# Attention scores of the output stage: one contraction over three parts of 32 rows, with the parts split a stage earlier and loaded from memory

## The edit

The queries and the landmark keys are split in the pseudo-inverse stage, by GpSimd, and stored in memory as high and low parts, the landmark keys ahead of the keys' chunks and the queries in 24 chunks behind the loads of the key parts. The output stage loads them as 3 x 32 rows (high, high, low of the queries against high, low, high of the landmark keys), the queries of each tile by three transfers, and makes the scores of a head by one product with a contraction over 96 rows and 128 columns, eight a tile. The query splits of GpSimd and the landmark key splits of VectorE in the output stage are gone. VectorE waits for the stored landmark keys before it writes the tile that held them.

```diff
--- before.py
+++ after.py
@@ -1101,6 +1101,7 @@
         k_hi = sb("k_hi", [P, 2, GRP], F32R)
         ql_hi = k_hi[:, :, :].rearrange("p s n -> p (s n)")[:, 0:NGR * LM].rearrange("p (n m) -> p n m", n=NGR)
         k_lo, ql_lo = k.k1.bitcast(F32R), k.q_l[:, :, :].bitcast(F32R)
+        q_lo, kl_hi, kl_lo = k.q1.bitcast(F32R), ql_hi, k.k_l.bitcast(F32R)
         dve_step, cleared, k_l_ready, ones_ready = sem("dve_step"), sem("cleared"), sem("k_l_ready"), sem("ones_ready")
         scores_done, shifted, exped, a_ready = sem("scores_done"), sem("shifted"), sem("exped"), sem("a_ready")
         at_done, at_copied, col_ready, col_t = sem("at_done"), sem("at_copied"), sem("col_ready"), sem("col_t")
@@ -1112,10 +1113,19 @@
         first_landed = sem("first_landed")
         ql_split, ql_stored, k_split, k_stored = (
             sem("ql_split"), sem("ql_stored"), sem("k_split"), [sem("k_stored0"), sem("k_stored1")])
+        kl_split, kl_stored = sem("kl_split"), sem("kl_stored")
         k_dram = [k.k1_parts[l].bitcast(F32).rearrange("(n p) s -> p n s", p=P) for l in range(2)]
         ql_dram = [k.ql_parts[l].bitcast(F32).rearrange("(n p) m -> p n m", p=P) for l in range(2)]
+        kl_dram = [k.kl_parts[l].bitcast(F32).rearrange("(n p) m -> p n m", p=P) for l in range(2)]
+        q_dram = [k.q1_parts[l].bitcast(F32).rearrange("(n p) s -> p n s", p=P) for l in range(2)]
         NS = SEQ // GRP
         z_t = k.z_t
+
+        def chunks(eng, of):
+
+            for n in turns(eng, NGR, 1):
+                for c in range(NS):
+                    yield n, c, NS * (NGR * of + n) + c
 
         def flat(t, n):
             return t[:, n, :, :].rearrange("p h m -> p (h m)")
@@ -1126,15 +1136,19 @@
                 sp.wait_ge(ql_split, 2)
                 for l, part in enumerate((ql_hi.bitcast(F32), k.q_l[:, :, :])):
                     sp.dma_start(ql_dram[l], part).then_inc(ql_stored, 16)
-                for n in turns(sp, NGR, 1):
-                    for c in range(NS):
+                sp.wait_ge(kl_split, 2)
+                for l, part in enumerate((kl_hi.bitcast(F32), k.k_l)):
+                    sp.dma_start(kl_dram[l], part).then_inc(kl_stored, 16)
+                for of, (whole, dram) in enumerate(((k.k1, k_dram), (k.q1, q_dram))):
+                    for n, c, g in chunks(sp, of):
                         s, cols = c % 2, slice(c * GRP, (c + 1) * GRP)
-                        sp.wait_ge(k_split, 2 * (NS * n + c) + 2)
-                        for l, part in enumerate((k_hi[:, s:s + 1, :].bitcast(F32), k.k1[:, bass.ds(n, 1), cols])):
-                            sp.dma_start(k_dram[l][:, bass.ds(n, 1), cols], part).then_inc(k_stored[s], 16)
+                        sp.wait_ge(k_split, 2 * g + 2)
+                        for l, part in enumerate((k_hi[:, s:s + 1, :].bitcast(F32), whole[:, bass.ds(n, 1), cols])):
+                            sp.dma_start(dram[l][:, bass.ds(n, 1), cols], part).then_inc(k_stored[s], 16)
                 sp.wait_ge(ql_stored, 32)
+                sp.wait_ge(kl_stored, 32)
                 for s in range(2):
-                    sp.wait_ge(k_stored[s], 32 * (NGR * NS // 2))
+                    sp.wait_ge(k_stored[s], 2 * 32 * (NGR * NS // 2))
 
             @block.gpsimd
             def _(pool):
@@ -1146,22 +1160,31 @@
                 pool.wait_ge(ql_split, 1)
                 nc.gpsimd.tensor_tensor(ql_lo, k.q_l[:, :, :], ql_hi.bitcast(F32), ALU.subtract).then_inc(ql_split, 1)
                 pool.wait_ge(ql_stored, 32)
-                for n in turns(pool, NGR, 1):
-                    for c in range(NS):
+                pool.wait_ge(k_l_ready, 1)
+                nc.gpsimd.tensor_copy(kl_hi, k.k_l).then_inc(kl_split, 1)
+                pool.wait_ge(kl_split, 1)
+                nc.gpsimd.tensor_tensor(kl_lo, k.k_l, kl_hi.bitcast(F32), ALU.subtract).then_inc(kl_split, 1)
+                pool.wait_ge(kl_stored, 32)
+
+                def split(of, whole, low):
+
+                    for n, c, g in chunks(pool, of):
                         s, cols = c % 2, slice(c * GRP, (c + 1) * GRP)
-                        keys = k.k1[:, bass.ds(n, 1), cols]
-
-                        wait_apart(pool, k.spare, (k_stored[s], 32 * (NS // 2 * n + c // 2)))
-                        nc.gpsimd.tensor_copy(k_hi[:, s:s + 1, :], keys).then_inc(k_split, 1)
-                        wait_apart(pool, k.spare, (k_split, 2 * (NS * n + c) + 1))
-                        nc.gpsimd.tensor_tensor(k_lo[:, bass.ds(n, 1), cols], keys, k_hi[:, s:s + 1, :].bitcast(F32),
+                        rows = whole[:, bass.ds(n, 1), cols]
+
+                        wait_apart(pool, k.spare, (k_stored[s], 32 * (NS // 2 * (NGR * of + n) + c // 2)))
+                        nc.gpsimd.tensor_copy(k_hi[:, s:s + 1, :], rows).then_inc(k_split, 1)
+                        wait_apart(pool, k.spare, (k_split, 2 * g + 1))
+                        nc.gpsimd.tensor_tensor(low[:, bass.ds(n, 1), cols], rows, k_hi[:, s:s + 1, :].bitcast(F32),
                                                 ALU.subtract).then_inc(k_split, 1)
 
+                split(0, k.k1, k_lo)
                 for s in range(2):
                     pool.wait_ge(k_stored[s], 32 * (NGR * NS // 2))
                 load_query_parts(k, pool, 0, first_landed)
                 for h in range(HC):
                     load_key_parts(k, pool, 0, h, first_landed)
+                split(1, k.q1, q_lo)
                 pool.wait_ge(first_landed, 16 * PARTS * (1 + HC))
 
             @block.vector
@@ -1208,6 +1231,7 @@
                 nc.vector.reciprocal(row[:, 3:4], row[:, 2:3]).then_inc(scale_ready, 1)
                 dve.wait_ge(scale_cast, 1)
                 link(nc.vector.tensor_copy(inv[:, :], banks[:, 5, 0:1]))
+                dve.wait_ge(kl_stored, 32)
                 for n in range(NGR):
                     nc.vector.tensor_scalar(flat(z_t, n), flat(a, n), inv[:, 0:1], None, ALU.mult).then_inc(zt_ready, 1)
                 with dve.Fori(0, NI) as i:
@@ -1598,8 +1622,8 @@
     nc, banks = k.nc, k.banks
     ctx, sb, sem = stage(k, "out1")
     with ctx:
-        q_hi, q_lo = sb("q_hi", [P, 2, CH, P], F32R), sb("q_lo", [P, 2, CH, P], F32R)
-        kl_hi, kl_lo = sb("kl_hi", [P, NGR, HC * LM], F32R), sb("kl_lo", [P, NGR, HC * LM], F32R)
+        ROWS = PARTS * DH
+        q_w, kl_w = sb("q_w", [ROWS, 2, HEADS, P], F32R), sb("kl_w", [ROWS, NGR * HC, LM], F32R)
         probs = k.z_t[:, :, :, :].rearrange("p (s j) h m -> p s (j h) m", s=2)
         probs_t = sb("probs_t", [P, 2, HEADS, P])
         neg_max = sb("neg_max", [P, 2, HEADS])
@@ -1615,8 +1639,9 @@
         junk = sb("junk", [P, D])
         y_w = sb("y_w", [P, 2, D])
         score = sb("score", [P, 1])
-        w_landed, kl_split, staged, s_done, max_ready, exp_done = (
-            sem("w_landed"), sem("kl_split"), sem("staged"), sem("s_done"), sem("max_ready"), sem("exp_done"))
+        w_landed, kl_landed, s_done, max_ready, exp_done = (
+            sem("w_landed"), sem("kl_landed"), sem("s_done"), sem("max_ready"), sem("exp_done"))
+        q_landed = [sem("q_landed0"), sem("q_landed1")]
         tr_v, tr_a, copied_v, copied_a, pv_done = (
             sem("tr_v"), sem("tr_a"), sem("copied_v"), sem("copied_a"), sem("pv_done"))
         inv_ready, normed, conv_added, ot_done, ot_copied = (
@@ -1659,21 +1684,27 @@
         with stage_block(k, "out1") as block:
             @block.sync
             def _(sp):
+                def load_queries(s, par, b):
+
+                    for part, l in enumerate(Q_PARTS):
+                        sp.dma_start(q_w[part:ROWS:PARTS, par, :, :].bitcast(F32),
+                                     k.q1_parts[l, b * D:(b + 1) * D, bass.ds((s - b * TB) * P, P)].rearrange("(h d) m -> d h m", d=DH).bitcast(F32)
+                                     ).then_inc(q_landed[par], 16)
+
+                load_queries(0, 0, 0)
+                for part, l in enumerate(K_PARTS):
+                    sp.dma_start(kl_w[part:ROWS:PARTS, :, :].bitcast(F32),
+                                 k.kl_parts[l].rearrange("(h d) m -> d h m", d=DH).bitcast(F32)).then_inc(kl_landed, 16)
                 sp.dma_start(pool_w[:, :], k.pool_w.rearrange("d o -> o d").to_broadcast([P, D])).then_inc(w_landed, 16)
                 sp.dma_start(pool_b[:, :], k.pool_b.rearrange("(o d) -> o d", o=1).to_broadcast([P, 1])).then_inc(w_landed, 16)
                 sp.wait_ge(w_landed, 32)
+                for s, par, b in steps(sp):
+                    if tile(s, -1):
+                        wait(sp, s_done, s)
+                        load_queries(s + 1, 1 - par, batch(s, -1, b))
 
             @block.gpsimd
             def _(pool):
-                def stage_q(s, par, b):
-
-                    q = k.q1[:, b * CH:(b + 1) * CH, bass.ds((s - b * TB) * P, P)]
-                    wait(pool, s_done, s - 1)
-                    nc.gpsimd.tensor_copy(q_hi[:, par, :, :], q).then_inc(staged, 1)
```

(32 more changed lines are left out.)

## The computation

```python
q = to_heads(q) * SCALE
k = to_heads(k)
v = to_heads(v)
l = n // M                                    # n = 2304 tokens, M = 128 landmarks
q_l = q.reshape(b, HEADS, M, l, DH).mean(3)
k_l = k.reshape(b, HEADS, M, l, DH).mean(3)
attn1 = jax.nn.softmax(jnp.einsum('bhnd,bhmd->bhnm', q, k_l), -1)
attn2 = jax.nn.softmax(jnp.einsum('bhid,bhjd->bhij', q_l, k_l), -1)
attn3 = jax.nn.softmax(jnp.einsum('bhmd,bhnd->bhmn', q_l, k), -1)
out = attn1 @ _moore_penrose_pinv(attn2) @ (attn3 @ v)
```

## The kernel as it stood

| | before |
|---|---|
| time, median of 3 runs | 1510.83 us (1510.35 to 1511.84) |
| profiled execution: its own time, its span | 1513.73 us, 1512.2 us |
| busy in the span: TensorE, VectorE, ScalarE, GpSimd | 1357.2, 995.8, 735.5, 368.1 us |
| pseudo-inverse stage | 514 to 657.6 us |
| stage of landmark values and convolution | 657.6 to 838 us |
| output stage | 838 to about 1040 us |
| steady stretch of the output stage | 855 to 1000 us, 28 tiles |

### One profiled run, no edit

The page is one execution under the profiler, slowest core; times in us unless marked ns, Lnnn a source line. Parts: engine busy times, 40 slices in busy tenths (PEclk is TensorE's granted clock), DMA queues, the critical chain, the costliest instruction groups (busy, mean ns, idle before and its releaser), DMA issues. The chain is left out here.

```text
span 1512.2 us, 31971 instructions
## 1 busy us (share of the span) xinstructions
PE 1357.2 (90%) x10316; PEld 1200.5 (79%) x10316; DVE 995.8 (66%) x2272; ACT 735.5 (49%) x1968; POOL 368.1 (24%) x522
## 2 busy tenths in 40 slices
PE   3991989999799769999999899997599999999998
PEld 3991767777589659965568799994399999999998
DVE  4551998999699664467731588885356656666654
ACT  3551877888556325556641466662233333333332
POOL 1002122222121165003100355552122213222210
PEclk7996899999989969999989999998799999999999
DMA  6688787878211046026600000000300100200000
GB/s 208 235 312 275 232 258 249 271 261 272 78 53 53 4 164 182 13 68 137 138 1 0 5 1 1 2 0 1 100 12 1 56 22 21 77 1 0 11 21 31
DMA packets 100544, 144.80 MB, mean 96 GB/s; under 512 B 15195, under 2 KB 86171, under 8 KB 98915
## 3 DMA queue, kind: packets, MB, share of 16 engines
q1 hardware_dynamic: 88546, 105.64, 21.2%
q0 software_dynamic: 11904, 37.97, 9.5%
HBM read 97.71 MB, written 44.48 MB: 94 GB/s over the span
## 5 line engine op out<-in xcount | busy, mean ns | idle before, releaser
L2146 ACT ACTIVATE moe_hid<-banks,moe_b 128x384 f32<-128x384 f32 x192 | 111.7, 582 | 268.2 <-PE banks L121 268.2
L2187 DVE CAST moe_hid_hi<-moe_hid 128x384 fp32r<-128x384 f32 x192 | 106.4, 554 | 150.2 <-ACT moe_hid L2146 148.8
L761 ACT ACTIVATE na_probs<-banks,na_neg_max 96x252 f32<-96x252 f32 x384 | 174.5, 461 | 56.4 <-DVE na_neg_max L697 52.9
L697 DVE TENSOR_REDUCE na_neg_max<-banks 96x2 f32<-96x504 f32 x192 | 125.5, 670 | 33.7 <-PE banks L608 33.7
L119 PE MATMUL banks<-moe_y_hi,moe_w_hi 128*128 128x384 f32 x384 | 132.2, 344 | 12.1 <-DVE moe_w_lo L2211 12.0
L2189 DVE TENSOR_TENSOR moe_hid_lo<-moe_hid,moe_hid_hi 128x384 fp32r<-128x384 f32 x192 | 129.4, 674 | 6.7
L119 PE MATMUL banks<-moe_hid_hi,moe_w_hi 128*128 128x384 f32 x384 | 130.2, 339 | 0.0
L120 PE MATMUL banks<-moe_y_lo,moe_w_hi 128*128 128x384 f32 x384 | 129.9, 338 | 0.0
L121 PE MATMUL banks<-moe_y_hi,moe_w_lo 128*128 128x384 f32 x384 | 129.8, 338 | 0.0
L121 PE MATMUL banks<-moe_hid_hi,moe_w_lo 128*128 128x384 f32 x384 | 129.1, 336 | 0.0
L120 PE MATMUL banks<-moe_hid_lo,moe_w_hi 128*128 128x384 f32 x384 | 129.0, 336 | 0.0
(11 more groups left out here) (299 smaller groups left out, 3412.5 us busy)
## 6 DMA issues: line engine op xcount, KB each, us to landing
na_k_w<-k_parts SPq DMA_DIRECT2D x24, 672.0 KB, 7.4
k_w<-k_parts POOLq DMA_DIRECT2D x48, 288.0 KB, 7.7
na_v_w<-v_pad SPq DMA_DIRECT2D x96, 126.0 KB
q_parts<-qkv_qk SPq DMA_DIRECT2D x24, 384.0 KB, 3.4
k_parts<-qkv_qk SPq DMA_DIRECT2D x24, 384.0 KB, 4.1
na_q_w<-q_parts SPq DMA_DIRECT2D x24, 384.0 KB, 6.3
moe_raw_w<-in_w SPq DMA_DIRECT2D x8, 1024.0 KB
na_k_w<-k_parts POOLq DMA_DIRECT2D x12, 672.0 KB, 6.4
```

Source lines behind the costliest of these rows:

```text
L697: nc.vector.tensor_reduce(neg_max[:, c, 2 * p:2 * p + 2], banks[0:QT, S_BANK + p, 0:2 * KEYS].rearrange("p (e m) -> p e m", e=2), axis=AX. ...
L761: nc.scalar.activation(probs[:, p % 2, e, :], banks[0:QT, S_BANK + p, e * KEYS:(e + 1) * KEYS], ACT.Exp, bias=neg_max[:, c, h:h + 1], accu ...
L2146: nc.scalar.activation(hid[:, m % RAW, :], banks[:, H_BANK + m % 2, 0:GRP], ACT.Gelu, bias=b1[:, n, m:m + 1]).then_inc(h_act, 1)
L2187: nc.vector.tensor_copy(hid_hi[:, m % RING, :], hid[:, m % RAW, :]).then_inc(hid_hi_ready, 1)
```

## Measured

Run time went up by 1.5%.

The changed kernel takes 1536.13 us (median of 4 runs, 1530.55 to 1538.54) against 1511.34 us before (4 runs, 1510.35 to 1514.78): ratio 1.0148, 95% interval 1.0126 to 1.0169. It is slower, by 1.5%. The prediction was 1509.8 us, range 1501.5 to 1519.0. The traced execution of the changed kernel was the shortest of its four, with a span of 1529.0 us against 1512.2, so the traces hold 17 us of the difference of 25.

What follows compares the result with a forecast made beforehand. The prediction took the tensor engine to set the output stage's pace, the vector engine close behind. Steady tiles -12, stage start +3, pseudo-inverse stage +7, lower clock +1 gave -1 us: 1509.8 us, range 1501.5 to 1519.0.

Steps and rivals of the forecast that it cites:

- TensorE's clock in the first tiles: Output stage, first tiles: no term for a lower clock; the prediction priced one only for the stage after the pseudo-inverse.
- The start of the output stage: Output stage's start: waits for 1.2 MB in 512-byte pieces instead of two vector operations, about 3 us more.
- each tile's queries asked for a whole tile ahead and hidden: Output stage: a tile's loads are requested a whole tile ahead and stay hidden, so no cost was counted.
- 1 us behind the pseudo-inverse: Stage after the pseudo-inverse: the idle tensor engine may start it at a lower clock, 1 us more.
- The gain in the steady tiles: Output stage: 0.33 us less a tile, 12 us less over 36 tiles.
- The cost of a narrow product: Output-stage scores: eight 128-column products with own weight loads, estimated at 0.12 us each, 0.95 us together.
- the 0.4 us a tile of the forecast: Output-stage scores on the tensor engine: about 1.35 us a tile falls to 0.95 us, 0.4 us less.
- VectorE was said to need 4.8 us a tile: Output stage: the vector engine, with its waits on itself, needs about 4.8 us a tile, limiting the gain.
- The queries' splits in the pseudo-inverse's stage: Pseudo-inverse stage: GpSimd's added splits and stores outlast its free time; stage ends 6 to 7 us later.
- The forecast's own terms: Pseudo-inverse stage: landmark keys 5 us, query chunks 54.5, last store 3, shared DMA engines 4; about 66 against 61 free.
- each narrow product at 0.21 us: Strongest slower case, output-stage scores: narrow products cost like four passes, 0.35 us a tile slower, 1534 us; slower overall 0.30.
- The milder one: Milder slower case: only the query split's 10 us remain, output-stage tile stays at 5.1 us, 1519 us; slower overall 0.30.

Runs made afterwards that it cites:

- Splits alone: Kernel before, with only the pseudo-inverse stage changed to split and store queries and landmark keys, output stage as before: 1524.08 us, ratio 1.0088.
- the output stage alone: Kernel before, with only the output stage changed, loading stored key parts and landmark query parts of the same shapes instead: 1526.57 us, ratio 1.0093.
- the one with the waits filled: Changed kernel plus unread 512-column fp32 products, 11 ahead of the first tile's scores and 4 ahead of the second's: 1532.95 us, ratio 1.0124.

## Looking back

### Why the prediction was wrong

The prediction expected no change to speak of, 1509.8 us; the kernel went from 1511 to 1536 us. The main cause is that TensorE ran the first tiles of the output stage at half its clock, and the prediction did not have it: those tiles took 10.4 us more. The second is the longer stage of the pseudo-inverse, 7.1 us, which was forecast. The gain in the later tiles, 7.8 us, was too small to pay for them. Between the forecast of 1 us less and the 16.8 us more of the two traces lie 10.4 us of slow first tiles, 2.4 us of a first wait sized too small and 4.2 us of gain that did not come; the rest nearly cancels (4.7 us more ahead of the changed stages, 2.4 us less between them).

- **The step that failed most: TensorE's clock in the first tiles, a term put at nothing.** The scores of the first tile waited 8.55 us for their loads, the granted clock fell to 0.50, and it was back only 33 us after the first scores, although TensorE was busy without a pause for the last 21.5 us of that. Tiles 0 to 5 took 32.2 us instead of 21.8. Some 1.5 us of this are the second tile's wait for its queries: with these loaded early the tiles took 30.7 us. The rest goes with the clock, and what keeps the clock down is the narrow products in the mix, not the wait. With the six 512-column products of before and the same idle time forced on TensorE (7.84 us), the clock was back after 4 us, the same tiles took 20.9 us, and the kernel only 2.5 us more. With the eight 128-column products and such wide ones added in the first six tiles, about 8.3 us of more work at full clock (36 products at 0.23 us), the clock was back after 13 us instead of 33 and the tiles took 25.7 us. Shortening the wait from 8.55 to 5.68 us did not help (clock back after 33 us again), and keeping TensorE busy through the wait only moved the fall to the next gap, of 1.91 us in the pipeline's fill, from where it stayed low for 31 us. Whether it is their 128 columns or the weight load of each, no run separates. The Trainium skill, page "TensorE: Matmul & The Clock Gate", section "Why this matters for your kernels", asks for TensorE to be kept continuously busy, and warns of idle gaps between bursts. That gaps cost the clock, these traces confirm (8.55, 7.84 and 5.68 us); that being busy brings it back they do not, since at a busy share of 21.50 in 21.50 us it stayed at 0.50. Here the measurement decides, and a busy share is not enough to tell by.

- **The start of the output stage, forecast at 3 us more.** The wait itself grew by 5.4 us: the first maximum came 9.9 us after the stage's start instead of 4.5. The loads, 1.2 MB in 512-byte pieces, were issued one behind the other from 847.4 and landed by 855.3. Under-sized by 2.4 us. The prediction also had each tile's queries asked for a whole tile ahead and hidden; the second tile's were asked for only at 856.7, behind the first loads, and TensorE waited another 3.43 us for them (counted in the slow tiles above). From the third tile on they were hidden. What the idle time would do to the clock was priced at 1 us behind the pseudo-inverse, and at nothing here.

- **The gain in the steady tiles, forecast at 12 us.** The cost of a narrow product was right: eight weight loads in 0.97 us, where 0.95 had been estimated. TensorE gained more by it than the 0.4 us a tile of the forecast, 0.55 us (1.47 to 0.92 us for a tile's scores). But 30 tiles went from 159.0 to 151.2 us, 7.8 us, 0.26 us a tile and not 0.33, and the first five gained nothing. VectorE was said to need 4.8 us a tile. The 14 unrolled tiles take that (4.80 us), with TensorE full as well; the tiles in the loops take 5.21 and 5.30 us, next to the 5.30 us of before (the prediction's 5.18 us was 145 us over 28 tiles and too short). In the loops most steps of VectorE's normalization wait 0.15 to 0.22 us for the one before, about what the loop costs more; no run tried a loop without these waits. The mechanism was right, the size was not.

- **The queries' splits in the pseudo-inverse's stage, forecast at 6 to 7 us.** The mechanism was right: GpSimd's chain outlasts the iterations and the stage grows by 7.1 us in the trace, 7.8 us with these splits alone. The size came out with some luck. The forecast's own terms (5 + 54.5 + 3 + 4 = 66.5 us against 61 us free) give 5.5 us and not 6 to 7, and the added work took 71.2 us: the landmark keys 5.24 us (5 forecast), the queries 62.2 us (58.5 forecast, with one wait of 9.58 us while the key loads filled the DMA engines), the last store and the stage's end 3.8 us (3 forecast). Against 61 us that would be 10 us more; 3 of them came back, because GpSimd began the added work 1.5 us earlier in the stage, split the key chunks 0.7 us faster and had some 0.8 us more than the 61 us that were read. TensorE idles 8.03 us at the stage's end. The low clock in the stage behind it did come (0.50 from before its first product until 680.5, against a dip of 6.8 us before the change), but that stage was 2.4 us shorter, not 1 us longer.

- **Two ways to a slower result were named.** One had each narrow product at 0.21 us, and 1534 us. At full clock they are 0.12 us apart, so it did not happen; they cost 0.22 us only while the clock was at 0.50, and that 1534 us is near the measured time is accident. The milder one had the two added costs stay and a tile at 5.1 us, 1519 us. It was nearer than the forecast: the steady tiles took 5.04 us on average and the added costs 7.1 and 5.4 us. It too lacked the slow first tiles.

What stays open: the traces account for 17 us, of which 4.7 us lie ahead of the pseudo-inverse, in code that the change does not touch (that part ran from 510.1 to 520.6 us over the traced kernels). The medians differ by 25 us. Splits alone cost 12.4 us and the output stage alone 14.9 us by their medians, where their traces show stages 7.8 + 2.1 and 8.7 us longer. The traced executions of these kernels are at or near the short end of their runs; what the longer ones add was not traced.

### What to carry to other kernels

When wide matmuls are traded for fewer columns in narrow ones, look at every place where TensorE stands idle for some us, above all the start of a stage and the fill of a pipeline: here, with the wide ones the granted clock was back 4 to 6 us after the first product, with the narrow ones after 31 to 34 us, and that took more (10.4 us) than 30 tiles gained (7.8 us). Read the granted clock by stretches there, not the busy share, which was full at 50 matmuls in 10 us as at 86. And a step moved to an idle engine is free only up to that engine's own slack in that stage: some 61 us were free here, the moved work took 71 us, and the stage grew by 7.1 us.

### What the runs showed of the hardware

- With narrow products in the mix the granted clock stayed at 0.50 for 31 to 34 us (four kernels), though TensorE was busy without a pause for the last 21.5 us of it or more; the same stage with 512-column products returned to 1.00 in 4 to 6 us (two kernels), with both kinds mixed in 13 us. The narrow mix holds 1.00 once it has it: the steady stretch of 151 us is at 1.00 throughout. In three of the four kernels the clock came back right behind the first 256-column products of the projection (in the changed kernel these began at 886.41 and the clock was back at about 888.7); in the one with the waits filled it took 11 us more, until the second group of them. Whether they were the reason was not tried.
- The clock fell beside short waits in the fill too: 2.24 us in the kernel before, 1.91 us in the changed one with its first waits filled.
- An fp32r product of 96 rows with 128 columns and a weight load of its own costs 0.12 us at full clock (0.97 us for eight weight loads) and 0.22 us at half (1.78 us for eight); 512-column ones follow one another in 0.23 us at full clock.
